# Query products among the splits of Wq's first chunk, first content of the heads by single tiles, and four smaller moves

**Profiler page.** The page is one execution under the profiler, slowest core; times in us unless marked ns, Lnnn a source line. Parts: engine busy times, 40 slices in busy tenths (PEclk is TensorE's granted clock), DMA queues, the critical chain, the costliest instruction groups (busy, mean ns, idle before and its releaser), DMA issues.

```text
span 920.9 us, 19042 instructions
## 1 busy us (share of the span) xinstructions
PE 893.8 (97%) x6866; PEld 817.3 (89%) x6866; DVE 684.5 (74%) x1090; ACT 627.5 (68%) x1093; POOL 488.4 (53%) x334
## 2 busy tenths in 40 slices
PE   8999999999999999999999999999799999999997
PEld 7998888888887799999999999987689999899997
DVE  6446766768446568888888888996988888987754
ACT  5424434565445568888888888886778787887862
POOL 0220000045443897677677777773176667376663
PEclk9999999999999999999999999999999999999999
DMA  8464766778754879565655656555233443224221
GB/s 337 187 255 183 296 238 243 278 259 323 275 193 130 247 225 289 179 216 175 192 174 176 217 175 199 166 203 194 82 137 114 161 148 126 92 93 182 93 92 47
DMA packets 80695, 174.81 MB, mean 190 GB/s; under 512 B 7632, under 2 KB 57584, under 8 KB 78064
## 3 DMA queue, kind: packets, MB, share of 16 engines
q1 hardware_dynamic: 79920, 173.63, 53.9%
q10 hardware_dynamic: 704, 0.23, 0.1%
HBM read 161.51 MB, written 11.53 MB: 188 GB/s over the span
## 4 chain that ended last, share of the span: by engine, by line
PE 77%; DVE 8%; ACT 5%; POOL 3%; DMA 3%; issue 2%; SPq 0%; DVEq 0%; ACTq 0%; POOLq 0%
PE bank L51 19%; PE bank L53 19%; PE bank L52 19%; PE bank L1422 4%; PE bank L1423 3%; PE bank L1393 3%; PE bank L561 2%; PE bank L1818 2%; PE bank L2105 2%; PE bank L1438 2%; POOL W_all L2346 1%; DMA ring<-in_ctx_dram 1%; DMA ring<-in_L_attn_Wq_rope_dram 1%; POOL wl L1017 1%; ACT ring L1902 1%
## 5 line engine op out<-in xcount | busy, mean ns | idle before, releaser
L1017 POOL TENSOR_TENSOR wl<-ring,wh 128x1024 fp32r<-128x1024 f32 x68 | 161.7, 2400 | 0.0
L51 PE MATMUL bank<-act_all,W_all 128*128 128x256 f32 (+1 forms) x512 | 153.9, 301 | 2.3 <-POOL W_all L2346 1.9
L51 PE MATMUL bank<-act_all,wh 128*128 128x256 f32 x512 | 144.5, 282 | 1.4 <-POOL wl L1017 0.8
L52 PE MATMUL bank<-act_all,wh 128*128 128x256 f32 x512 | 144.1, 282 | 0.0
L53 PE MATMUL bank<-act_all,W_all 128*128 128x256 f32 (+1 forms) x512 | 144.0, 281 | 0.0
L53 PE MATMUL bank<-act_all,wl 128*128 128x256 f32 x512 | 143.8, 281 | 0.0
L525 POOL TENSOR_TENSOR xa_WT_l<-ring,xa_WT_h 128x1024 fp32r<-128x1024 f32 x16 | 43.3, 2724 | 175.0 <-ACT xa_WT_h L520 165.1
L2346 POOL TENSOR_TENSOR W_all<-rnd,W_all 128x512 fp32r<-128x512 f32 x72 | 92.2, 1290 | 56.5 <-ACT W_all L2231 51.3
L1630 DVE TENSOR_TENSOR pl<-bank,ph 128x512 f16<-128x512 f32 x128 | 88.1, 688 | 44.4 <-ACT ph L1569 41.6
L1014 POOL CAST wh<-ring 128x1024 fp32r<-128x1024 f32 x68 | 68.8, 1040 | 69.3 <-PE bank L53 63.9
L51 PEld LDWEIGHTS bank<-act_all,W_all 128*128 128x128 f32 x512 | 97.1, 190 | 3.5 <-POOL W_all L2346 2.6
(11 more groups left out here) (279 smaller groups left out, 2571.1 us busy)
## 6 DMA issues: line engine op xcount, KB each, us to landing
ring<-in_ctx_dram SPq DMA_DIRECT2D x16, 2048.0 KB, 8.0
ring<-in_L_attn_Wq_rope_dram SPq DMA_DIRECT2D x32, 1024.0 KB, 6.5
ring<-in_L_ffn_W_dram SPq DMA_DIRECT2D x14, 2048.0 KB, 7.6
panel<-in_L_ffn_W_dram SPq DMA_DIRECT2D x48, 512.0 KB, 4.3
w1p<-in_L_ffn_W_dram SPq DMA_DIRECT2D x16, 512.0 KB, 4.1
ring<-in_L_xattn_Wq_dram SPq DMA_DIRECT2D x2, 2048.0 KB, 11.9
ring<-in_L_xattn_Wk_dram SPq DMA_DIRECT2D x2, 2048.0 KB, 7.8
ring<-in_L_attn_Wo_dram SPq DMA_DIRECT2D x4, 1024.0 KB, 5.0
```

The costliest lines, as they stand in the source:

```text
L51: pe.matmul(out, lh, rh, start=start, stop=False, skip_group_check=True)
L52: pe.matmul(out, lh, rl, start=False, stop=False, skip_group_check=True)
L1017: pool.tensor_tensor(half_of(l, i), half_of(r, i), f32(half_of(h, i)), ALU.subtract).then_inc(w_lo, 1)
```

**Old kernel.**

- time, median of 3 runs (lowest to highest): 922.15 us (921.53 to 922.99)
- the profiled execution: own time, span: 922.77 us, 920.9 us
- TensorE busy, weight load busy: 893.8 us (97%), 817.3 us (89%)
- VectorE, ScalarE, GpSimd busy: 684.5 us, 627.5 us, 488.4 us
- granted clock of TensorE, mean: 0.997
- chain that ended last: TensorE's share, DMA's share: 77%, 3%
- wait of TensorE ahead of the last layernorm's first transposes (L212): 1.65 us
- wait of TensorE ahead of the masked rows (L2145): 1.42 us
- wait of TensorE ahead of the scaled rows (L2162): 0.62 us
- six zero products of 512 columns (L221, at 650.72 us): 1.63 us

**Reference program.**

```python
x = x + xattn(layernorm(x), ctx)      # Q = y Wq^T + bq, K = ctx Wk^T + bk, softmax(QK^T/sqrt(1024)) @ ctx
x = x + attn(layernorm(x))            # 128 heads of 8: c_q, c_kv = y Wq_down, y Wkv_down
                                      # scores = (q_content.k_content + q_rope.k_rope) / sqrt(72)
                                      # q_rope = y Wq_rope (1024 x 8192); softmax(scores) @ v, then @ Wo
x = x + linear8bit(linear8bit(layernorm(x), W1, b1), W2, b2)   # rows quantised to int8 steps, outlier columns apart
```

**Patch.** In the query stage the first query tile's products come before the turns of Wq's second chunk and not behind two of them; the turn of b1 and the first two turns of that chunk stand inside them. Wk's first products (tile 0, chunk 0) come before the products with bk. In the content stage the first pair's stores are cut to single tiles: tile 0 is stored at once, tile 1 later; the spreading of the rope keys is issued one buffer at a time, two of three later; the load of the heads' first content is issued ahead of the third group's Wq_rope. The table load goes from before the copies of the rope keys and the latents to behind the values. At the feed-forward stage's start there are 5, 4 and 2 more zero products in three places, and in the first step VectorE rounds one more W1 tile before it scales the first outputs, which ScalarE then biases two slots later.

```diff
-            def main_q(pe, c, jj):
+            def main_q(pe, c, jj, between=None):
...
+                    if between is not None:
+                        between(k)
...
-                pe.wait_ge(in_bias, 64)
-                pe.wait_ge(tb_lo, 8)
-                pe.transpose(bank[7][:, 0:NF], b1rows[:, :], ident[0:NF, 0:NF]).then_inc(b1_ready, 1)
-                landed(pe, 1, USE_WQ)
-                for k in range(KT):
+
+                def first_turns(k):
+
+                    if k == 4:
+                        pe.wait_ge(in_bias, 64)
+                        pe.wait_ge(tb_lo, 8)
+                        pe.transpose(bank[7][:, 0:NF], b1rows[:, :], ident[0:NF, 0:NF]).then_inc(b1_ready, 1)
+                        landed(pe, 1, USE_WQ)
+                    if k in (4, 5):
+                        turn(1, k - 4)
+
+                main_q(pe, 0, 0, first_turns)
+                for k in range(2, KT):
...
+                wk_products(0, 0)
                 pe.wait_ge(ob_lo, KT)
...
+                            if (i, c) != (0, 0):
+                                wk_products(i, c)
...
+            stored_left = sem("stored_left")
+
+            def store_tiles(sp, i, tiles, done):
                 for s in range(SLOTS):
                     part = con_l if s == 2 - i else con_h
                     sp.dma_start(content_dram[i][tiles, s * P:(s + 1) * P, :].rearrange("t p q -> p t q"),
-                                 f32(part[i][:, tiles, :])).then_inc(stored[u], 16)
+                                 f32(part[i][:, tiles, :])).then_inc(done, 16)
...
-                    for b in range(QBUF):
-                        sp.dma_start(f32(kmix[0:ROPE, b * GROUP:(b + 1) * GROUP, :]),
-                                     f32(krope[0:ROPE, 1, :]).unsqueeze(1).to_broadcast([ROPE, GROUP, T])).then_inc(k_spread, 16)
+                    spread_keys(sp, 0)
                     for i in range(2):
-                        store_content(sp, 0, i)
-                    sp.wait_ge(k_spread, QBUF * 16)
+                        sp.wait_ge(con_lo, i + 1)
+                        store_tiles(sp, i, slice(0, 1), stored[0])
...
-                    load_exp(act, ident[:, 0:1])
                     act.wait_ge(e_ready, 1)
...
                             act.activation(value_part(kt, h, 0), by_head(bank[2 * kt + h][:, :]), ACT.Copy).then_inc(v_hi, 1)
+                    load_exp(act, ident[:, 0:1])
...
+                        elif g == 4:
+                            sp.wait_ge(stored_left, 2 * SLOTS * 16)
+                        if g in (1, 2):
+                            sp.wait_ge(k_spread, (g + 1) * 16)
...
-                    next_w(2)
+                    sp.wait_ge(k_spread, 16)
+                    sp.wait_ge(cleared, 2 * QBUF + 1)
                     for g in range(FIRST, NG):
                         if valid(g - 2):
                             store_outputs(sp, g - 2)
                         if valid(g + 2):
                             content(g + 2)
+                        if g == FIRST:
+                            next_w(2)
+                        if g < FIRST + 2:
+                            spread_keys(sp, g - FIRST + 1)
+                        if FIRST < g < FIRST + 3:
+                            store_tiles(sp, g - FIRST - 1, slice(1, 2), stored_left)
...
-            TILES_AT_FIRST = ((), (), (), (), (0, 1), (2,), (3,), ())
+            TILES_AT_FIRST = ((), (), (), (), (), (0, 1), (2,), (3,))
+            BIASED_AT_FIRST = ((), (), (), (), (), (), (0,), (1, 2, 3))
...
-                        keep_warm(pe, 4, 3)
+                        keep_warm(pe, 4, 8)
...
-                        keep_warm(pe, 2, 6)
+                        keep_warm(pe, 2, 10)
                         for h in range(2):
                             pe.wait_ge(y_masked, 4 + 4 * h)
...
-                        keep_warm(pe, 2, 5)
+                        keep_warm(pe, 2, 7)
                         pe.wait_ge(m_max, 2 * QT)
...
-                    step(0, 0, None, None, first=True, tiles=TILES_AT_FIRST)
+                    step(0, 0, None, None, first=True, tiles=BIASED_AT_FIRST)
```

More of the change, by code:

```diff
@@ L353, in query_tensor, with wk_products @@
                     main_q(pe, 1, jj)
+                def wk_products(i, c):
+                    v = KT + i
+                    if c == 0:
+                        pe.wait_ge(ob_lo, v - 3)
+                    for j in range(CH):
+                        r = CH * c + j
+                        if j < 2:
+                            pe.wait_ge(wk_dve, 2 * c + j + 1)
+                        else:
+                            pe.wait_ge(wk_pool, 2 * c + j - 1)
+                        last = product(pe, bank[4 + v % 4][:, 0:T],
+                                       (nat_h(c)[:, j, i * P:(i + 1) * P], nat_l(c)[:, j, i * P:(i + 1) * P]),
+                                       (act_h[1][:, r, :], act_l[1][:, r, :]), r == 0, r == KT - 1)
+                    if c == 1:
+                        last.then_inc(ob_ready, 1)
+                wk_products(0, 0)
                 pe.wait_ge(ob_lo, KT)
@@ L985, in build @@
             stored = [sem(f"stored{u}") for u in range(KT // 2)]
-            def store_content(sp, u, i):
-                sp.wait_ge(con_lo, 2 * u + i + 1)
-                tiles = slice(2 * u, 2 * u + 2)
+            stored_left = sem("stored_left")
+            def store_tiles(sp, i, tiles, done):
                 for s in range(SLOTS):
@@ L993, in store_content @@
                     sp.dma_start(content_dram[i][tiles, s * P:(s + 1) * P, :].rearrange("t p q -> p t q"),
-                                 f32(part[i][:, tiles, :])).then_inc(stored[u], 16)
+                                 f32(part[i][:, tiles, :])).then_inc(done, 16)
+            def store_content(sp, u, i):
+                sp.wait_ge(con_lo, 2 * u + i + 1)
+                store_tiles(sp, i, slice(2 * u, 2 * u + 2), stored[u])
             w_hi, w_lo = sem("w_hi"), sem("w_lo")
@@ L1028, in build, with spread_keys @@
                 cq, ckv = sb(pr, "cq", [P, T]), sb(pr, "ckv", [P, T])
+                def spread_keys(sp, b):
+                    sp.dma_start(f32(kmix[0:ROPE, b * GROUP:(b + 1) * GROUP, :]),
+                                 f32(krope[0:ROPE, 1, :]).unsqueeze(1).to_broadcast([ROPE, GROUP, T])).then_inc(k_spread, 16)
                 def content_sync(sp):
```

**Outcome.** The edit hardly moved the run time (-0.43%).

| | before | after |
|---|---|---|
| time, median of 7 runs each (lowest to highest) | 922.15 us (921.53 to 926.07) | 918.63 us (917.86 to 919.72) |
| ratio after / before, 95% interval | | 0.9957 (0.9944 to 0.9971) |
| timed once more, with 13 and 6 runs | 922.98 us (919.97 to 926.78) | 918.06 us (917.00 to 918.72) |
| ratio of that, 95% interval | | 0.9946 (0.9929 to 0.9964) |
| the profiled execution: own time, span | 922.77 us, 920.9 us | 918.27 us, 916.4 us |

The kernel became faster by 3.5 us in the first measurement and by 4.9 us in the second; the intervals overlap.

What follows compares the result with a forecast made beforehand. TensorE, busy for 97% of the span, was taken to bound the kernel. Terms 1.3 + 1.1 + 0.4 + 0.5 + 1.0 = 4.3 us, less some met by other waits, left 3.8 us: 918.4 us, 8 chances in 10 between 916.3 and 920.6.

Steps and rivals of the forecast that it cites:

- waits of 1.4 and 1.1 us: Query stage: first query tile's products take about 1.3 of 1.4 us waiting for VectorE; Wk's first products fill 1.1 us.
- 0.4 us from the table load: Content stage: the 1.28 us table load no longer delays the latents' copies; about 0.4 of a 0.98 us wait goes.
- 0.5 us from loading the first content early: Content stage: loading ahead of a 1 MB transfer ends a 0.94 us wait; half counted, as GpSimd's split stands behind.
- Rounding one W1 tile in VectorE's idle time: Feed-forward start: closes most of GpSimd's 1.3 us of gaps, behind which TensorE waits 1.9 us; 1.0 us gained.
- the clock is full already: Added zero products, about 0.27 us each, fit into waits of 1.65, 1.42 and 0.62 us at full clock; nothing gained.

**Why the prediction was right, and one step of it wrong.**

The time forecast was 918.4 us, and 918.63 us was measured, 918.06 us the second time. The direction and the place of the largest gain were right. Point by point:

- The main cause is the query stage. Its two moves were to fill waits of 1.4 and 1.1 us, of which the forecast counted 2.4 us. With these two moves alone the kernel took 920.86 us against 923.04 us, a ratio of 0.9973 (0.9963 to 0.9983), which is 2.5 us. In all four traces with the two moves the context's first turn comes 58.3 to 58.5 us behind Wq's first turn, and 61.0 us in all four without them. The products go into a time in which TensorE waited for VectorE, and the stages behind do not take the gain back.
- The content stage was to give 0.4 us from the table load and 0.5 us from loading the first content early. With this part alone the kernel took 921.71 us against 923.04 us, ratio 0.9983 (0.9972 to 0.9994): 1.6 us (0.6 to 2.6), an interval that holds the forecast. The wait behind the table load fell by 0.46 us as forecast (0.98 to 0.52 us). The wait of 0.94 us for the content vanished, but the wait for GpSimd's split of Wq_rope grew from 0.84 to 1.4 us, as the halving of this term to 0.5 us had assumed. The 0.94 us itself was one execution's: three other traces with the old order have no such wait, and 1.55 to 2.05 us for GpSimd instead. Over four traces each the two waits together fell from 1.84 to 1.44 us, so the 0.5 us holds as a net of both.
- Rounding one W1 tile in VectorE's idle time was to give 1.0 us. The wait for GpSimd did fall, from 1.9 to 0.8 us, and 0.4 to 0.6 us came back as a wait for ScalarE's scaled rows. With this alone the kernel took 922.72 us against 923.04 us, ratio 0.9992 (0.9980 to 1.0004), so the time neither shows nor excludes the term; its net of waits in the traces is 0.5 to 0.7 us. GpSimd's gaps, which this step was to close, moved behind the splits for which TensorE waits: from 680 to 690 us they grew from 1.3 to 2.7 us.
- The step that failed is that the clock is full already, so that the added zero products bring nothing. In the trace that was read it was full where they stand, from 647 to 662 us, but the mean of 0.997 hid a stretch of 3.4 us at 1.2 GHz around 687 us. In other executions the clock falls where they stand: in three of the six profiled ones without the added products it fell near 650 us, behind a wait of 1.65 us, and in one of these the eight turns, the zero products and the waits up to the masked rows took 8.02 us and not 7.15 us. With the added products that wait is 0.5 us, and in two profiled executions the clock did not fall there. With them taken out of the changed kernel it took 919.03 us, and 918.06 us with them, timed side by side; the mean granted clock of the executions was 0.9968 without and 0.9983 with them. So they bring up to about 1 us, though they fill only time in which TensorE waits. The size is open: the ratios to the kernel before, 0.9958 (0.9941 to 0.9975) and 0.9946 (0.9929 to 0.9964), overlap, and the first measurement of the whole change, at 918.63 us, gave 0.9957.

That the total came out so near the forecast is in part luck. The content stage measured 1.6 us where 0.9 us was counted, the zero products perhaps up to 1 us in place of nothing, and the rounding is not measured well enough to say; intervals of about 1 us to either side are too wide to tell which errors cancelled.

The Trainium skill, "TensorE: Matmul & The Clock Gate", Part 1 (What's actually happening), says of the slow matmuls with which a kernel starts that their number is "run-variable": it differs between runs of the same kernel. The traces here show the like in the middle of a kernel: of the eight profiled executions, two with the whole change have no half clock while TensorE works, and the six others, of the kernel before, of the kernels with one part changed or eight zero products added, and of the change without the added zero products, have one to three stretches of about 3.4 us each, at one or more of three places.

The Trainium skill, "ScalarE: Activation LUTs", What ACT_TABLE_LOAD costs, gives about 1283 ns for the load, and about 1380 ns more for a drain. The rows agree with the first (1.28 us); of the second they show nothing here, since the next activation before the change began at 299.80 us, 1.29 us behind the load's start at 298.51 us. The measurement decides: only 1.5 us with the activation itself could be gained, and 0.46 us was, because the second latent was late anyway.

**What to carry to other kernels.**

Look for work that is ready when the bounding engine waits, and move it there; where that engine bounds all that follows, the wait that is filled reaches the end of the kernel, as 2.5 us did here. Where nothing useful is ready, zero products can stand in a long wait: here 11 more of them cost nothing, and the mean granted clock was 0.9983 with them and 0.9968 without, which may be worth up to 1 us. Read a wait in several executions before its price goes into a sum. Read the granted clock in windows of half a microsecond over the whole span and over several executions: a mean of 0.997 can hold a loss of more than a microsecond.

**What the runs showed that was not expected.**

- The clock explains much of the spread between executions of one kernel. Of 35 executions of the kernel before, the 18 with a mean granted clock of 0.996 or less took 924.2 us on average, and the 17 with 0.997 or more 922.3 us. The mean clock differs by 0.0023 between these two groups and by 0.0028 between the whole change and the kernel before in the second measurement (0.9983 and 0.9955). By that, an estimate from runs that may differ in more than the clock, some 2 of the 4.9 us came with the clock there.
- The clock fell only behind idle stretches of TensorE, but not behind each: the same wait of 1.65 us ahead of the third layernorm's turns was followed by half clock in three profiled executions, and not in three others, that of the kernel before among them. In the content stage's part alone it fell only 1.7 us after TensorE had gone on. What decides it was not tried.
- The first turn of Wq began between 11.7 and 13.1 us in eight profiled executions, on either side of the change (11.9 us before; 12.8 and 11.7 us in two executions after). The loads ahead of it are untouched by the change. This alone moves an execution by up to 1.4 us, as much as any of the smaller parts, so that two single executions cannot rank them.
